# A fused four-layer transformer kernel: an adapter's first matmul folded through (I + W0), two products token-major, tile 1 moved into the rounds

## The chip, the cores and the metric

The program runs on one NeuronCore of a Trainium2 chip (trn2). The metric is the device time of one execution in microseconds. Engines: PE (TensorE), DVE (VectorE), ACT (ScalarE), POOL (GpSimd), SP (SyncE, which only issues DMAs).

## What is computed

x has 2 batches of 1024 tokens of width 256, fp32. Four residual layers follow each other, each with weights that a batch picks by an index:

```
x = x + (x @ W0[subj].T + b0[subj])
x = x + (LN(x + relu(x @ W1[lang] + b1) @ W2[lang] + b2) * gamma[lang] + beta[lang])
x = x + (gelu(x @ fc1.T + fc1_b) @ [fc2 ; experts[exp]].T + bias)
x = x + LoRA-MLP(x): relu(x @ wi'.T) @ wo'.T, wi' and wo' = base + 2 * low-rank terms of subj
```

W0 is 256x256, W1 256x64, W2 64x256, fc1 and wi 1024x256, fc2 and wo 256x1024.

## The kernel before

Tokens go in four tiles of 512 (two per batch). Activations lie feature-major: 128 partitions of features (K = 2 halves) by 512 tokens. Every fp32 operand is split into a high part (`_hi`, the rounding to fp32r) and a low part (`_lo`, what is left), and a product is three matmuls (lines 589 to 591, `exact`): hi x hi, hi x lo, lo x hi. ACT makes high parts, DVE low parts, POOL low parts of some weights (`BY_POOL`). Weights are loaded in pieces (fc1_0, fc1_1, fc2_0, ..., wo_1), turned on PE (line 594) and split.

`PLAN` is one list of stages; each engine walks it and does its part of each stage, in order, with semaphores between them. Ahead of round 0 stands a list written by hand. Then come 64 rounds, 8 for each of the 8 phases (layer 2 or 3 of one tile, `PHASES`): round g has up(g) (six matmuls into `hid_ps`), hid_lo(g-1) on DVE, extra stages placed by `put`, and down(g-2) (six matmuls into `acc`). At the end of a phase `res` adds `acc` to the residual on DVE, and after layer 2 ACT and DVE split the new x (res_hi, `res_lo`). An "up" of layer 3 waits for the hid_lo two rounds back, one of layer 2 for ACT's `hid`.

The stages of a tile in layers 0 and 1, before: x_in (turn, split), l0 (x @ W0, 12 matmuls), x1 (DVE: + b0 + x), x1_hi, x1_lo, l1a (six matmuls), h1 (ACT, relu, twice), h1_lo, l1b, s (DVE: + b2 + x1), ln_in (PE turns s to token-major), statistics on DVE up to `var_eps` (lines 1005 to 1010), `rstd` on POOL (line 1111), ln_norm (half on DVE, half on ACT), ln_out (PE turns back), x2 (DVE: gamma, + x1 + beta), x2_hi, x2_lo. Tile 0 runs wholly and tile 1 up to l1a ahead of round 0. The small PSUM results of all stages share areas (`make_areas`): areas 0 and 1 are the two halves of `pairs`, 2 and 3 are `hid_ps` and `acc`, used only ahead of round 0; a stage waits until the last one in its area is read (`drained`). LoRA's terms go through lora_a, lora_b_wi, lora_b_wo, then w_lora (product), the merge on DVE with the turned weights, and w_split (ACT, POOL). SP issues the loads in its own order; a piece waits for its slot of `raw`.

## Time and profile before

| | |
|---|---|
| median of 3 runs | 249.98 us (249.68 to 250.07) |
| profiled execution | 252.15 us, span of its instructions 250.5 us |
| PE busy | 237.6 us (95%), 1094 matmuls |
| DVE, ACT, POOL busy | 144.0, 120.5, 50.1 us |
| first matmul of round 0 | 36.56 us into the span |
| mean granted clock of TensorE | 0.986 of full |

Times in the trace count from the first instruction of the span. "Busy" leaves out waiting, and an engine that is not the last to arrive may idle at no cost. Rows of one engine overlap a little, since an instruction starts before the last one is written out.

### The profile page before, as it was taken

The numbers are of one execution on the slowest core, as the hardware profiler recorded it, in microseconds if no ns is written. First come the engines' busy times: TensorE is split into PE (matmuls) and PEld (weight loads), VectorE is DVE, ScalarE is ACT, GpSimd is POOL, SyncE is SP. The second block draws the span as 40 slices with busy tenths as digits, with TensorE's granted clock in tenths as the row PEclk, the third lists the DMA queues.
The fourth block names the chain that finished last, engine by engine and source line by source line (L and its number), as shares of the span: only waits on it lengthen the run. The fifth ranks groups of instructions, "written<-read, shape, count | busy, mean of one in ns | idle before, by whom it ended". The sixth has DMA issues, their size and how long they took to land.

```text
span 250.5 us, 3064 instructions
## 1 busy us (share of the span) xinstructions
PE 237.6 (95%) x1094; PEld 189.4 (76%) x1094; DVE 144.0 (57%) x213; ACT 120.5 (48%) x191; POOL 50.1 (20%) x41
## 2 busy tenths in 40 slices
PE   7699679999899999999999999999999999999993
PEld 6576656878678887888888787788888888888882
DVE  0554996567399987974294558844654552226222
ACT  3637668385757383353465382434455531221111
POOL 3220923225020743010070000100033330000000
PEclk9679999999999999999999999999999999999999
DMA  5772519328300000000032000000050000004102
GB/s 140 209 229 84 142 51 247 47 41 175 89 3 3 0 0 0 3 0 0 0 47 40 0 0 3 3 0 0 0 80 6 0 1 3 0 0 62 22 3 84
DMA packets 29934, 11.36 MB, mean 45 GB/s; under 512 B 23239, under 2 KB 28831, under 8 KB 29919
## 3 DMA queue, kind: packets, MB, share of 16 engines
q1 hardware_dynamic: 29726, 11.16, 19.2%
q8 instruction: 9, 0.15, 0.2%
q14 instruction: 7, 0.05, 0.1%
q0 software_dynamic: 192, 0.01, 0.0%
HBM read 9.06 MB, written 2.10 MB: 45 GB/s over the span
## 4 chain that ended last, share of the span: by engine, by line
PE 87%; DVE 5%; ACT 2%; DMA 2%; SPq 1%; issue 1%; POOL 0%; ACTq 0%
PE hid_ps L589 13%; PE hid_ps L590 12%; PE hid_ps L591 12%; PE acc L589 12%; PE acc L590 12%; PE acc L591 12%; PE pairs L594 6%; DMA x_tok<-in_x_dram 2%; PE pairs L589 2%; PE pairs L591 2%; PE pairs L590 2%; PE pairs L699 1%; DVE shift L1016 1%; DVE lb L1039 1%; ACT lb L890 1%
## 5 line engine op out<-in xcount | busy, mean ns | idle before, releaser
L918 ACT ACTIVATE hid_hi<-hid_ps 128x512 fp32r<-128x512 f32 x32 | 19.1, 596 | 51.3 <-PE hid_ps L591 51.3
L1063 DVE SCALAR_TENSOR_TENSOR hid_lo<-hid_ps,hid_hi 128x512 fp32r<-128x512 f32 x32 | 22.0, 687 | 33.7 <-ACT hid_hi L918 33.7
L913 ACT ACTIVATE hid_hi<-hid_ps,bias 128x512 fp32r<-128x512 f32 x32 | 22.0, 687 | 39.4 <-PE hid_ps L591 39.2
L939 DVE TENSOR_TENSOR hid_lo<-hid,hid_hi 128x512 fp32r<-128x512 f32 x32 | 28.2, 885 | 14.7 <-ACT hid L916 14.7
L589 PE MATMUL acc<-hid_hi,fc_hi 128*128 128x512 f32 x64 | 26.3, 411 | 0.1
L589 PE MATMUL acc<-hid_hi,wo_hi 128*128 128x512 f32 x64 | 25.6, 399 | 0.0
L589 PE MATMUL hid_ps<-res_hi,fc_hi 128*128 128x512 f32 x64 | 25.4, 398 | 0.0
L589 PE MATMUL hid_ps<-res_hi,wi_hi 128*128 128x512 f32 x64 | 25.4, 396 | 0.0
L590 PE MATMUL hid_ps<-res_lo,fc_hi 128*128 128x512 f32 x64 | 25.3, 395 | 0.0
L591 PE MATMUL acc<-hid_hi,fc_lo 128*128 128x512 f32 x64 | 25.3, 395 | 0.0
L590 PE MATMUL acc<-hid_lo,fc_hi 128*128 128x512 f32 x64 | 25.3, 395 | 0.0
L590 PE MATMUL hid_ps<-res_lo,wi_hi 128*128 128x512 f32 x64 | 25.2, 394 | 0.0
L591 PE MATMUL hid_ps<-res_hi,fc_lo 128*128 128x512 f32 x64 | 25.2, 394 | 0.0
L591 PE MATMUL hid_ps<-res_hi,wi_lo 128*128 128x512 f32 x64 | 25.2, 394 | 0.0
L590 PE MATMUL acc<-hid_lo,wo_hi 128*128 128x512 f32 x64 | 25.2, 394 | 0.0
L591 PE MATMUL acc<-hid_hi,wo_lo 128*128 128x512 f32 x64 | 25.2, 394 | 0.0
L916 ACT ACTIVATE hid<-hid_ps,bias 128x512 f32<-128x512 f32 x32 | 21.8, 681 | 0.0
L939 DVE TENSOR_TENSOR res_lo<-res,res_hi 128x512 fp32r<-128x512 f32 (+1 forms) x20 | 19.3, 988 | 2.7 <-ACT res_hi L923 2.1
L1104 POOL TENSOR_TENSOR wi_lo<-merged,wi_hi 128x1024 fp32r<-128x1024 f32 x4 | 9.9, 2464 | 34.5 <-ACT wi_hi L902 34.5
L589 PEld LDWEIGHTS acc<-hid_hi,fc_hi 128*128 128x128 f32 x64 | 12.0, 188 | 3.5 <-issue 1.2
L589 PEld LDWEIGHTS hid_ps<-res_hi,wi_hi 128*128 128x128 f32 x64 | 12.0, 187 | 3.3 <-DVE hid_lo L1063 0.3
L589 PEld LDWEIGHTS hid_ps<-res_hi,fc_hi 128*128 128x128 f32 x64 | 12.0, 188 | 3.2 <-ACT hid L916 0.4
(126 smaller groups left out, 417.9 us busy)
## 6 DMA issues: line engine op xcount, KB each, us to landing
raw<-in_L_cond_fc_w_dram SPq DMA_DIRECT2D x3, 512.0 KB, 5.0
out_dram<-out_tok SPq DMA_DIRECT2D x24, 64.0 KB, 2.0
x_tok<-in_x_dram SPq DMA_DIRECT2D x2, 512.0 KB, 4.0
raw<-in_L_cond_wi_dram SPq DMA_DIRECT2D x2, 512.0 KB, 4.1
raw<-in_L_cond_wo_dram SPq DMA_DIRECT2D x2, 512.0 KB, 5.3
x_tok<-in_x_dram SPq DMA_DIRECT2D x16, 64.0 KB, 2.4
raw<-in_L_cond_weight_dram SPq DMA_DIRECT2D x2, 256.0 KB, 2.9
raw<-in_L_cond_fc_w_dram SPq DMA_DIRECT2D x2, 256.0 KB, 3.8
```

The lines of the kernel that those rows point to most:

```text
L589: mm(dst, w_hi, a_hi, start=start, stop=False)
L590: mm(dst, w_hi, a_lo, start=False, stop=False)
L591: return mm(dst, w_lo, a_hi, start=False, stop=stop)
L594: return nc.tensor.transpose(dst, source, ident[0:source.shape[0], 0:source.shape[0]])
L699: last = mm(dst[:, c * TOKENS:(c + 1) * TOKENS], w2_both[0:A, c * P:(c + 1) * P], h1_lo[:], start=False, stop=True)
L890: fn(lb[:, at:at + n * P].rearrange("r (p j) -> r j p", j=n), source[0:3 * RANK2, 0:n * P].rearrange("r (j p) -> r j p", j=n), ACT.Copy, s ...
L913: fn(dst, hid_ps[:, arg % 2], ACT.Gelu, bias=bias_fc1(j)).then_inc(hid_hi_s, 1)
L916: fn(hid[:, n % 2], hid_ps[:, arg % 2], ACT.Gelu, bias=bias_fc1(j)).then_inc(hid_full, 1)
L918: fn(dst, hid_ps[:, arg % 2], ACT.Relu).then_inc(hid_hi_s, 1)
L939: return v.tensor_tensor(lo, whole, hi.bitcast(F32), ALU.subtract)
L1063: v.scalar_tensor_tensor(out=hid_lo[:, s], in0=hid_ps[:, arg % 2], scalar=0.0, in1=hid_hi[:, s].bitcast(F32), op0=ALU.max, op1=ALU.subtrac ...
L1104: return g.tensor_tensor(lo, whole, hi.bitcast(F32), ALU.subtract)
```

## The change

1. W0 gets the unit matrix added to its diagonal (`w_diag`, DVE), so l0 gives x + x @ W0 at once and the copy of x and stage x1 go. b0 is no longer added there.
2. l1a no longer waits for x1: its weight is (I + W0) @ W1, computed on PE in plain fp32 (`w_fold`, eight passes, and b0 @ W1 in one column), split by ACT and DVE; it multiplies x itself, and the bias of h1 is b1 + b0 @ W1. `first_loads` (W1 twice, b0, b1 in two halves) is issued by ACT ahead of its first copy in batch 0, by SP after round 0's place in batch 1.
3. l0 and l1b come out token-major: x and h1 are the stationary operands in blocks of 128 tokens, the weights move, 256 columns at a time. b0 + b2 enters l1b by rows of ones in h1_lo (`row_loads`, `w_bias`). ln_in goes. ACT copies l0's result (`x1_copy`); s, the statistics, `centre` ((s - mean) * gamma) and `x2_tok` (* rstd + x1) run on DVE in place in x_tok, token-major, four instructions of 128x256 each for the last two; ln_norm, x2_base and the old x2 go. After ln_out ACT and DVE split straight from PSUM with b0 + beta as bias, and ACT writes the whole x2 behind that. Tiles 2 and 3 are turned in place, without xt.
4. Order: tile 1's l1a, h1, l0, l1b and the rest stand in rounds 1 to 6, the turns of fc2_1, fc1_1, wi_0 and wi_1 in rounds 0, 1, 6 and 7 and no longer ahead of round 0. x_in(1) stays ahead. Layer-1 stages of tiles 2 and 3 stand in rounds 15 to 22 and 29 to 36, with fewer rounds between l1b and ln_out. fc2_1 is split by DVE instead of POOL. Areas go to whichever is free first.

```
-KEEP_WARM = 4, 0
+KEEP_WARM = 6, 0
...
-    plan = [("x_in", 0), ("w_plain", w0_), ("x_in_lo", 0), ("w_hi", w0_), ("w_lo", w0_), ("x_copy", 0), ("x_in", 1),
...
+    plan = [("x_in", 0), ("b0", 0), ("w_diag", 0), ("x_in_lo", 0), ("w_fold", 0), ("w_plain", w0_), ("w_fold_lo", 0),
+            ("w_hi", w0_), ("w_lo", w0_), ("w_adapt", 0), ("l1a", 0), ("h1", 0), ("h1_lo", 0), ("l0", 0), ("x1_copy", 0), ("l1b", 0), ("s", 0),
+            ("bias", 0), ("w_plain", fc1_0), ("w_hi", fc1_0), ("stats", 0), ("w_lo", fc1_0), ("x_in", 1),
...
-        for name, at in (("x_in", 0), ("x_in_lo", 1), ("l0", 2), ("x1", 2), ("x1_hi", 3), ("x1_lo", 4), ("l1a", 5),
...
+        for name, at in (("x_in", 0), ("x_in_lo", 1), ("l1a", 2), ("h1", 2), ("h1_lo", 3), ("l0", 3), ("x1_copy", 3), ("l1b", 4), ("s", 4),
+                         ("stats", 4), ("centre", 5), ("x2_tok", 5), ("ln_out", 6), ("x2_hi", 6), ("x2_lo", 7), ("x2", 7)):
...
+    for at, piece in ((0, fc2_1), (1, fc1_1)):
+        for name in ("w_plain", "w_hi", "w_lo"):
+            put(at, name, piece)
+    for at, name in ((1, "l1a"), (1, "h1"), (1, "h1_lo"), (2, "l0"), (2, "x1_copy"), (2, "l1b"), (2, "s"), (3, "stats"), (3, "centre"), (4, "x2_tok"),
+                     (4, "ln_out"), (5, "x2_hi"), (5, "x2_lo"), (6, "x2")):
         put(at, name, 1)
     put(5, "lora_a", 0)
...
+BY_POOL = [(0, piece) for piece in ("fc1_0", "fc2_0", "fc1_1")]
...
+        def first_loads(q, subj, lang, b):
+            for half in range(2):
+                q.dma_start(w1_raw[:, :, half * A:(half + 1) * A],
+                            w1[bass.ds(lang, 1)].rearrange("a (k p) n -> p (a k) n", p=P)).then_inc(fold_loaded[b], 16)
+            q.dma_start(b0_raw[0:K, b, :], as_rows(b0[bass.ds(subj, 1)])).then_inc(b0_loaded[b], 16)
+            for half in range(2):
+                q.dma_start(b0_raw[K:K + 1, b, half * A:(half + 1) * A], b1[bass.ds(lang, 1)]).then_inc(b0_loaded[b], 16)
...
+                elif name == "w_fold":
+                    slot = raw[:, SLOT[(arg, "w0")]]
+                    pe.wait_ge(fold_loaded[arg], 16 * 2)
+                    pe.wait_ge(diag_added, arg + 1)
+                    for k in range(K):
+                        for c in range(K):
+                            mm(dst[:, k * P:(k + 1) * P], slot[:, c * D + k * P:c * D + (k + 1) * P], w1_raw[:, c],
+                               start=c == 0, stop=c == K - 1)
+                    pe.wait_ge(b0_ready, arg + 1)
+                    for c in range(K):
+                        last = mm(dst[:, TOKENS:TOKENS + 1], w1_raw[:, c], bias_of(arg, "b0", c), start=c == 0, stop=c == K - 1)
+                    last.then_inc(pair_full, 1)
...
+                elif name == "l1a":
+                    s = arg % RES_SLOTS
+                    pe.wait_ge(fold_lo, arg // PER_BATCH + 1)
+                    for k in range(K):
+                        pe.wait_ge(x_lo, K * arg + k + 1)
+                        last = exact(dst[:, 0:TOKENS], w1_hi[:, k], w1_lo[:, k], res_hi[:, s, k], res_lo[:, s, k],
+                                     k == 0, k == K - 1)
+                    last.then_inc(pair_full, 1)
                 elif name == "l0":
                     s = arg % RES_SLOTS
                     wait_plain(pe, (arg // PER_BATCH, "w0"))
-                    for k in range(K):
...
+                    for i in range(BLK):
+                        for k in range(K):
+                            pe.wait_ge(x_lo, K * arg + k + 1)
+                            x_block_hi, x_block_lo = (r[:, s, k, i * P:(i + 1) * P] for r in (res_hi, res_lo))
+                            mm(dst[:, i * D:(i + 1) * D], x_block_hi, w0_hi[:, k], start=i % 2 == 0 and k == 0, stop=False)
+                            mm(dst[:, i * D:(i + 1) * D], x_block_hi, w0_lo[:, k], start=False, stop=False)
+                            last = mm(dst[:, i * D:(i + 1) * D], x_block_lo, w0_hi[:, k], start=False,
+                                      stop=i % 2 == 1 and k == K - 1)
+                        if i == BLK // 2 - 1:
+                            last.then_inc(half_full, 1)
                     last.then_inc(pair_full, 1)
                 elif name == "l1b":
+                    pe.wait_ge(adapt_lo, 2 * (arg // PER_BATCH + 1))
+                    pe.wait_ge(ones_ready, 1)
                     pe.wait_ge(h1_hi_s, arg + 1)
-                    for c in range(K):
...
                     pe.wait_ge(h1_lo_s, arg + 1)
-                    for c in range(K):
...
+                    for i in range(BLK):
+                        mm(dst[:, i * D:(i + 1) * D], h1_hi[:, i * P:(i + 1) * P], w2_both[:], start=i % 2 == 0, stop=False)
+                        last = mm(dst[:, i * D:(i + 1) * D], h1_lo[:, i * P:(i + 1) * P], w2_bias[:], start=False,
+                                  stop=i % 2 == 1)
+                        if i == BLK // 2 - 1:
                             last.then_inc(half_full, 1)
-                    last.then_inc(pair_full, 1)
...
                     last.then_inc(pair_full, 1)
                 elif name == "ln_out":
                     if arg == 0:
                         for n in range(KEEP_WARM[0]):
                             keep_busy(dst)
-                    for i in range(BLK):
...
+                    pe.wait_ge(x2_tok_full, BLK * (arg + 1))
+                    for k in range(K):
+                        for i in range(BLK):
                             last = turn(dst[:, k * TOKENS + i * P:k * TOKENS + (i + 1) * P],
                                         x_tok[:, arg % 2, i, k * P:(k + 1) * P])
+                        if k == 0:
+                            last.then_inc(half_full, 1)
                     last.then_inc(pair_full, 1)
...
+            act.wait_ge(subj_loaded, 16)
+            act.wait_ge(idx_loaded, 32)
+            subj, lang = (act.value_load(idx[0:1, n * B:n * B + 1], min_val=0, max_val=table.shape[0] - 1)
+                          for n, table in ((0, w0), (1, w1)))
+            first_loads(act, subj, lang, 0)
...
+                elif name == "w_fold":
+                    source = pair(stage)
+                    act.wait_ge(pair_full, PAIR_NO[stage] + 1)
+                    if arg:
+                        act.wait_ge(pair_full, PAIR_NO[("l1a", arg * PER_BATCH - 1)] + 1)
+                    fn(w1_hi[:], source[:, 0:D].rearrange("p (k n) -> p k n", k=K), ACT.Copy).then_inc(fold_hi, 1)
+                    act.wait_ge(b0_ready, arg + 1)
+                    fn(bias_of(arg, "b1_fold"), source[:, TOKENS:TOKENS + 1], ACT.Identity, bias=bias_of(arg, "b1")).then_inc(fold_hi, 1)
...
+                elif name == "x1_copy":
+                    if arg:
+                        act.wait_ge(x2_tok_full, BLK * arg)
+                    for half in range(2):
+                        wait_bank(act, ("l0", arg), half)
+                        fn(x1_tok[:, half * BLK // 2:(half + 1) * BLK // 2],
+                           pair(("l0", arg))[:, half * TOKENS:(half + 1) * TOKENS].rearrange("p (i d) -> p i d", d=D),
+                           ACT.Copy).then_inc(x1_copied, 1)
                 elif name == "x2_hi":
-                    s = arg % RES_SLOTS
...
+                    b, s = arg // PER_BATCH, arg % RES_SLOTS
+                    act.wait_ge(bias_ready, (K + 1) * (b + 1))
+                    for k in range(K):
+                        wait_bank(act, ("ln_out", arg), k)
+                        fn(res_hi[:, s, k], pair(("ln_out", arg))[:, k * TOKENS:(k + 1) * TOKENS], ACT.Identity,
+                           bias=bias_of(b, "b0_beta", k)).then_inc(x2_hi, 1)
+                elif name == "x2":
+                    b, s = arg // PER_BATCH, arg % RES_SLOTS
+                    if arg >= RES_SLOTS:
+                        act.wait_ge(out_turned, K * (out_before(arg - RES_SLOTS) + 1))
+                    for k in range(K):
+                        act.wait_ge(x2_lo, K * arg + k + 1)
+                        fn(res[:, s, k], pair(("ln_out", arg))[:, k * TOKENS:(k + 1) * TOKENS], ACT.Identity,
+                           bias=bias_of(b, "b0_beta", k)).then_inc(x2_full, 1)
...
+                elif name == "w_diag":
+                    dve.wait_ge(raw_loaded[SLOT[(arg, "w0")]], 16)
+                    if arg == 0:
+                        dve.wait_ge(ident_ready, 1)
+                    blocks = raw[:, SLOT[(arg, "w0")], 0:K * (D + P)].rearrange("p (c n) -> p c n", c=K)[:, :, 0:P]
+                    v.tensor_tensor(blocks, blocks, ident[:].unsqueeze(1).to_broadcast([P, K, P]), ALU.add).then_inc(diag_added, 1)
+                elif name == "w_fold_lo":
+                    dve.wait_ge(fold_hi, 2 * arg + 1)
+                    subtract_high(w1_lo[:], pair(("w_fold", arg))[:, 0:D].rearrange("p (k n) -> p k n", k=K),
+                                  w1_hi[:]).then_inc(fold_lo, 1)
...
                 elif name == "s":
-                    b, s = arg // PER_BATCH, arg % RES_SLOTS
...
+                    half = BLK // 2
+                    for n in range(2):
+                        wait_bank(dve, ("l1b", arg), n)
+                        dve.wait_ge(x1_copied, 2 * arg + n + 1)
+                        v.tensor_tensor(x_tok[:, arg % 2, n * half:(n + 1) * half],
+                                        source[:, n * TOKENS:(n + 1) * TOKENS].rearrange("p (i d) -> p i d", d=D),
+                                        x1_tok[:, n * half:(n + 1) * half], ALU.add).then_inc(s_full, 1)
+                elif name == "stats":
                     if arg:
                         dve.wait_ge(rstd_ready, arg)
                     done = (2 * BLK + 1) * arg
                     for i in range(BLK):
-                        wait_bank(dve, stage, 2 * i // BLK)
-                        v.bn_stats(stats[:, i, :], source[:, i * D:(i + 1) * D]).then_inc(stat_step, 1)
+                        dve.wait_ge(s_full, 2 * arg + 2 * i // BLK + 1)
+                        v.bn_stats(stats[:, i, :], x_tok[:, arg % 2, i, :]).then_inc(stat_step, 1)
...
-                elif name == "ln_norm":
+                elif name == "centre":
+                    b = arg // PER_BATCH
+                    dve.wait_ge(gamma_loaded[b], 16)
+                    for i in range(BLK):
+                        v.scalar_tensor_tensor(out=x_tok[:, arg % 2, i, :], in0=x_tok[:, arg % 2, i, :],
+                                               scalar=mv[:, i, 0:1], in1=gamma_all[:, b], op0=ALU.subtract,
+                                               op1=ALU.mult).then_inc(centred, 1)
+                elif name == "x2_tok":
                     dve.wait_ge(rstd_ready, arg + 1)
-                    ps = pair(("ln_in", arg))
...
+                    for i in range(BLK):
+                        dve.wait_ge(centred, BLK * arg + i + 1)
+                        v.scalar_tensor_tensor(out=x_tok[:, arg % 2, i, :], in0=x_tok[:, arg % 2, i, :],
+                                               scalar=rstd[:, i:i + 1], in1=x1_tok[:, i],
+                                               op0=ALU.mult, op1=ALU.add).then_inc(x2_tok_full, 1)
                 elif name == "x2_lo":
-                    s = arg % RES_SLOTS
+                    b, s = arg // PER_BATCH, arg % RES_SLOTS
                     for k in range(K):
                         dve.wait_ge(x2_hi, K * arg + k + 1)
-                        subtract_high(res_lo[:, s, k], res[:, s, k], res_hi[:, s, k]).then_inc(x2_lo, 1)
+                        v.scalar_tensor_tensor(out=res_lo[:, s, k], in0=pair(("ln_out", arg))[:, k * TOKENS:(k + 1) * TOKENS],
+                                               scalar=bias_of(b, "b0_beta", k), in1=res_hi[:, s, k].bitcast(F32),
+                                               op0=ALU.add, op1=ALU.subtract).then_inc(x2_lo, 1)
...
```

PE around the start of round 0. Before (`raw` are weights being turned, `ident` alone is a keep-busy product, `xt` is ln_in, `x_tok` ln_out, res with w is l1a of tile 1):

```order
L594 MATMUL hid_ps<-ident,raw 128x128 x8
L594 MATMUL pairs<-ident,raw 128x128 x8
L594 MATMUL acc<-ident,raw 128x128 x8
L598 MATMUL pairs<-ident 128x128 x4
L594 MATMUL pairs<-ident,x_tok 128x128 x8
...
L589 MATMUL pairs<-res_hi,w_hi 128x512
...
L594 MATMUL pairs<-ident,raw 128x128 x8
L589 MATMUL hid_ps<-res_hi,fc_hi 128x512
```

Turns of fc1_1 and fc2_1 (two of the three with `raw`) and l1a of tile 1 stand ahead of round 0 (hid_ps). PE at the same place now:

```order
L636 MATMUL hid_ps<-ident,raw 128x128 x8
L636 MATMUL acc<-ident,x_tok 128x128 x8
L636 MATMUL hid_ps<-ident,raw 128x128 x8
L640 MATMUL pairs<-ident 128x128 x6
L636 MATMUL pairs<-ident,x_tok 128x128 x8
L631 MATMUL hid_ps<-res_hi,fc_hi 128x512
...
L633 MATMUL hid_ps<-res_hi,fc_lo 128x512
L636 MATMUL pairs<-ident,raw 128x128 x8
...
L636 MATMUL pairs<-ident,raw 128x128 x8
L631 MATMUL pairs<-res_hi,w_hi 128x512
```

Round 0 starts right behind ln_out; the turns of fc2_1 and fc1_1 and l1a of tile 1 stand behind its first matmuls.

DVE in rounds 33 to 35 (tile 3; res from acc is the layer-2 residual of tile 2, its bias with it, lb a LoRA factor). Before:

```order
L1039 SCALAR_TENSOR_TENSOR lb<-pairs,lb 32x2x128
L1075 SCALAR_TENSOR_TENSOR res<-acc,bias,res 128x512 x2
L1063 SCALAR_TENSOR_TENSOR hid_lo<-hid_ps,hid_hi 128x512
L939 TENSOR_TENSOR res_lo<-res,res_hi 128x1024
L1005 BN_STATS stats<-pairs 128x6 x4
L1008 BN_AGGR mv<-stats 128x2 x4
L1010 TENSOR_SCALAR var_eps<-mv 128x4
L1063 SCALAR_TENSOR_TENSOR hid_lo<-hid_ps,hid_hi 128x512
L1016 SCALAR_TENSOR_TENSOR shift<-mv,rstd 128x4
L1019 TENSOR_SCALAR x_tok<-pairs,mv,rstd 128x256 x2
L1063 SCALAR_TENSOR_TENSOR hid_lo<-hid_ps,hid_hi 128x512 x2
```

The residual sums come ahead of the statistics here, and two instructions normalise. DVE in these rounds now:

```order
L1062 TENSOR_TENSOR x_tok<-pairs,x_tok 128x512 x2
L1071 BN_STATS stats<-x_tok 128x6 x4
L1074 BN_AGGR mv<-stats 128x2 x4
L1076 TENSOR_SCALAR var_eps<-mv 128x4
L1104 SCALAR_TENSOR_TENSOR lb<-pairs,lb 32x2x128
L1142 SCALAR_TENSOR_TENSOR res<-acc,bias,res 128x512 x2
L1128 SCALAR_TENSOR_TENSOR hid_lo<-hid_ps,hid_hi 128x512
L1008 TENSOR_TENSOR res_lo<-res,res_hi 128x1024
L1082 SCALAR_TENSOR_TENSOR x_tok<-x_tok,mv,gamma_all 128x256 x4
L1090 SCALAR_TENSOR_TENSOR x_tok<-x_tok,rstd 128x256 x4
L1128 SCALAR_TENSOR_TENSOR hid_lo<-hid_ps,hid_hi 128x512 x2
```

The statistics stand ahead of the residual sums instead of behind them, and centre and x2_tok (eight instructions) stand where two normalising ones stood.

DVE in rounds 2 to 4 now (statistics, centre and x2_tok of tile 1, between the hid_lo's):

```order
L1062 TENSOR_TENSOR x_tok<-pairs,x_tok 128x512 x2
L1008 TENSOR_TENSOR hid_lo<-hid,hid_hi 128x512
L1071 BN_STATS stats<-x_tok 128x6 x4
L1074 BN_AGGR mv<-stats 128x2 x4
L1076 TENSOR_SCALAR var_eps<-mv 128x4
L1082 SCALAR_TENSOR_TENSOR x_tok<-x_tok,mv,gamma_all 128x256 x4
L1008 TENSOR_TENSOR hid_lo<-hid,hid_hi 128x512
L1090 SCALAR_TENSOR_TENSOR x_tok<-x_tok,rstd 128x256 x4
L1008 TENSOR_TENSOR hid_lo<-hid,hid_hi 128x512
L1097 SCALAR_TENSOR_TENSOR res_lo<-pairs,bias,res_hi 128x512 x2
L1008 TENSOR_TENSOR hid_lo<-hid,hid_hi 128x512
```

Before, two `xt` and then the statistics of tile 1 (read from pairs) stood between those hid_lo's, and two normalising instructions; now eight (centre, x2_tok) do.

## Rows read from the trace of the kernel before

**Rows 1.** The page: busy time by engine.
```profile
PE 237.6 (95%) x1094; PEld 189.4 (76%) x1094; DVE 144.0 (57%) x213; ACT 120.5 (48%) x191; POOL 50.1 (20%) x41
```

**Rows 2.** Windows ahead of round 0 and of the rounds (engines busy, clock, DMA).
```profile
0.00:36.56 36.56, 28.75 (x148) 23.00 (x149) 20.80 (x33) 20.11 (x35) 13.58 (x20) 0.91 0.51 146
36.56:245.30 208.74, 207.54 (x941) 165.57 (x939) 122.50 (x180) 99.26 (x155) 36.49 (x21) 1.00 0.14 26
```

**Rows 3.** The chain in order of time: start us, us, what.
```profile
14.00 0.43 PE hid_ps L589
...
60.95 0.23 PE acc L589
...
66.52 2.16 DVE lb L1039
...
81.60 0.49 PE pairs L668 x4
...
109.46 0.87 PE pairs L594 x8
```

**Rows 4.** Timeline of PE: start us, us, engine, line, what, idle time before.
```profile
1.66 3.36 PE L598 MATMUL acc<-ident 128*128 128x128 f32 x14 [1.66 <-POOL ident L1093]
...
8.98 1.97 PE L594 MATMUL pairs<-ident,x_tok 128*128 128x128 f32 x8 [1.88 <-DMA x_tok<-in_x_dram]
...
28.61 1.16 PE L598 MATMUL pairs<-ident 128*128 128x128 f32 x8 [0.47 <-DVE raw L1044]
...
63.76 1.04 PE L594 MATMUL pairs<-ident,raw 128*128 128x128 f32 x8
```

**Rows 5.** Timeline of ACT (first row) and of DVE.
```profile
23.86 1.01 ACT L841 ACTIVATE merged<-hid_ps 128x1024 f32<-128x1024 f32 x1
...
103.99 1.42 DVE L1005 BATCH_NORM_STATS2 stats<-pairs 128x6 f32<-128x256 f32 x4
...
105.86 0.17 DVE L1010 TENSOR_SCALAR var_eps<-mv 128x4 f32<-128x4 f32 x1
...
154.71 1.41 DVE L1075 SCALAR_TENSOR_TENSOR res<-acc,bias,res 128x512 f32<-128x512 f32 x2
...
157.25 1.23 DVE L939 TENSOR_TENSOR res_lo<-res,res_hi 128x1024 fp32r<-128x1024 f32 x1 [0.53 <-ACT res_hi L923]
...
161.63 1.00 DVE L1019 TENSOR_SCALAR x_tok<-pairs,mv,rstd 128x256 f32<-128x256 f32 x2
```

**Rows 6.** Timeline of SyncE's queue.
```profile
1.76 0.65 SPq L525 DMA_DIRECT2D idx<-in_itok_B_dram  x2
...
4.40 0.41 SPq L475 DMA_DIRECT2D x_tok<-in_x_dram  x1
...
5.84 0.27 SPq L429 DMA_DIRECT2D bias_raw<-in_L_cond_b_dram  x1
```

**Rows 7.** DMA issues: count, KB each, median us to landing.
```profile
bias_raw<-in_L_cond_b_dram POOLq DMA_DIRECT2D x2, 0.2 KB, 2.1
```

**Rows 8.** Windows of one microsecond, PE alone.
```profile
8.00:9.00 1.00, 0.02 (x1) 0.87 0.52 119
...
15.00:16.00 1.00, 1.00 (x4) 0.72 1.09 258
```

**Rows 9.** Timeline of DVE and POOL.
```profile
28.58 2.31 DVE L1016 SCALAR_TENSOR_TENSOR shift<-mv,rstd 128x4 f32<-128x4 f32 x1
...
48.23 1.39 POOL L1111 TENSOR_TENSOR rstd<-var_eps,mhalf 128x4 f32<-128x4 f32 x1 [7.60 <-DVE var_eps L1010]
...
81.18 2.90 DVE L939 TENSOR_TENSOR hid_lo<-hid,hid_hi 128x512 fp32r<-128x512 f32 x1
...
92.91 0.68 DVE L939 TENSOR_TENSOR res_lo<-res,res_hi 128x512 fp32r<-128x512 f32 x1
...
93.33 2.52 POOL L1104 TENSOR_TENSOR wo_lo<-merged,wo_hi 128x1024 fp32r<-128x1024 f32 x1 [0.89 <-ACT wo_hi L902]
...
93.51 2.89 DVE L939 TENSOR_TENSOR hid_lo<-hid,hid_hi 128x512 fp32r<-128x512 f32 x1
```

392 lines of the change are left out of this document (170 added, 222 removed).

## The prediction

> **What bounds the kernel now.** The page comes first: TensorE (PE) is busy for 237.6 of 250.5 us [rows 1]. The three stretches then say where it is not busy: before the first matmul of round 0 at 36.56 us it works 28.75 us, from there to 245.30 it works 207.54 of 208.74, and the end takes 5.20 [rows 2]. So from 36.56 on the time is PE's list of work, and each microsecond of work that the change moves into the rounds costs one, each wait of PE there costs what it lasts, and only an earlier start of round 0 (call it F, now 36.56) gives anything back. The sum has four terms: F, the work moved, the waits in the rounds, the clock.
>
> **Prices.** Matmuls 512 wide follow each other 0.234 us apart (twelve from 60.95 to the turn at 63.76, [rows 3, 4]), so a "down" or "up" of six is 1.40; four of 256 columns take 0.49 (0.1225 each), eight turns 0.87, and at the lower clock a 512-wide one 0.43 [rows 3]. Eight passes of plain fp32 products took 1.16 (0.145 each), fourteen at the start of the program 3.36 (0.24 each) [rows 4]. VectorE (DVE): four statistics 1.42, the whole from the first statistic to var_eps 2.04 (103.99 to 106.03), one hid_lo behind another some 0.6 (92.91 to 93.51, [rows 9]), two residual sums 1.35 in a row [rows 5]. The new `centre` and `x2_tok` (128x256, two SBUF inputs) are not in the trace: the statistics of the same width run 0.34 apart, the two normalisations with two scalars 0.46 apart [rows 5]; I take 0.41, between them, so 1.65 for four and 3.3 for the eight of a tile (2.7 to 3.7).
>
> **Work moved into the rounds.** The first list of orders shows four turns of weights (fc2_1, fc1_1, wi_0, wi_1) at 0.87, 3.5 in all, that stood ahead of round 0 and are now in it. Tile 1's l1a (1.40) and l0 (24 matmuls of 256, 2.95) go in too. l0 of tiles 2 and 3 changes from 12 x 0.234 to 24 x 0.1225 (+0.3 for both), l1b of three tiles from 4 x 0.234 to 8 x 0.1225 (+0.1), the fold of batch 1 adds 8 passes of 0.145 and four one-column ones (taken as 0.3): 1.45. Three `ln_in` turns go: -2.6. Sum **+7.1 us**. In the whole kernel PE's work hardly changes (four turns, 3.5, against two folds, 2.9, and 0.7 of narrower matmuls), so a gain could only come from idle time.
>
> **The start.** ScalarE (ACT) now reads two indices and issues five loads ahead of its first copy. The last index is issued at about 2.15 and a small load lands 2.1 later, 4.3; one read of an index costs SyncE 1.0 (4.81 to 5.84), two make 6.3; five issues at 0.49, 0.49 and three times 0.35 end at 8.3, and the last, issued at 8.0, lands at 10.1 [rows 6, 7]. PE waits there for b0 and b1, with x long turned. Then: turn of b0 10.3; fold, 8 passes at 0.24 and small ones, 12.5; high part on ACT, low part on DVE, about 1.0 with hand-overs, 13.5; l1a at the low clock, 6 x 0.43, 16.1. Before, the granted clock fell in the microsecond after 8 (0.87 on average), in which PE worked 0.02 us, and came back in that after 15 (0.72), some 6.7 us after work was taken up at 8.98 [rows 4, 8]; here it should come back near 16.8, so l0 has 3 matmuls at 0.215 and 21 at 0.1225: 19.3. l1b 20.3; the second half of `s` 0.85 later, 21.15; var_eps 2.04 later: 23.2, against 27.4 before. That is the change's gain so far: 4.2 us.
>
> What follows is where I expect it to be lost. POOL makes the low part of fc1_0 and then of fc2_0, 2.4 us each, and both become ready while DVE runs `centre` and `x2_tok`: ACT makes two copies of each, 0.9 apart [rows 5], behind the turn of fc1_0 (21.3) and three small steps for the bias, and converts x_in(1) in between, so they are ready near 23.6 and 26.6. The rows show what happens then: hid_lo at 81.18, a kind that takes 0.69 alone, took 2.90 beside such a piece, and the tiny `shift` of 28.58, four columns, 2.31 [rows 9]. And POOL gets in between two DVE instructions: at 93.33 it stood behind res_lo (92.91 to 93.59) and ran ahead of hid_lo, which ended at 96.40 [rows 9]. So eight instructions in a row do not shield each other, and both pieces go in front of the last of them: 23.2 + 3.3 + 4.8 = 31.3. From there the first half of `ln_out` (0.65), x2_hi 0.70 and x2_lo 0.75 give F = 33.4: **-3.2 us**. Bounds: 28.6 if POOL never holds DVE, 34.4 if it does so a third time.
>
> On that third time a page goes further than the row. The reciprocal root on POOL lasts 1.0 us as a rule and lasted 1.39 at 48.23, beside a hid_lo [rows 9], so it too seems to want what DVE has; whether it then keeps DVE out no row shows. The Trainium skill, page "SBUF — State Buffer", section "SBUF: two separate sides", says the pair of ports is an exclusive lock that the first of the two gets for its whole instruction. By it the root, too, would hold DVE for 1.0 wherever `centre` follows var_eps, the second rival below; the sum leaves that out.
>
> **Waits in the rounds.** PE takes its list in order, so it stands at `ln_out` until all four `x2_tok` are done.
> - Round 4 (tile 1; third list of orders): between l1b and `ln_out` PE has two downs and two ups, 5.6. DVE has s 0.85, hid_lo 0.6, statistics 2.05, centre 1.65, hid_lo 0.6, x2_tok 1.65: 7.4. Wait 1.8.
> - Round 21 (tile 2): again 5.6, against 0.85 + 2.05 + 0.6 + 3.3 = 6.8. Wait 1.2.
> - Rounds 34 and 35 (tile 3; second list of orders): PE has 5.8 with two small turns. DVE has s 0.85, statistics 2.05, lb 0.4, the two sums of res(3) 1.35, hid_lo 0.6, a wait for ACT's res_hi of 0.5, res_lo 1.2, centre and x2_tok 3.3: 10.25 [rows 5]. Wait 4.4, part of it already at down(32), which needs res(3).
> - Round 9: before, PE stood 1.12 us there, because lb was finished 4.9 us after its turn (63.76 to 68.68) while PE had a big turn, a down and an up [rows 3, 4]. Now only the down, the up and two small turns (3.0) lie between, and b0(1), which takes the same area, waits: 1.9, so 0.8 more.
>
> In the other rounds DVE's copies and merges lie, by the same prices, ahead of PE's need; SyncE's queue is longer, but its loads for batch 1 stand behind PE's work of round 1 and are wanted in rounds 7 to 15. I count nothing; without that cover it is a microsecond or two. Sum **+8.2 us** (4 to 12).
>
> **The clock.** In the start of the new kernel PE's last work before `ln_out` (turns and six keep-busy products) ends near 26.5; it then stands some 5 us, longer than the gap before 8.98, of 1.88 us, at which the granted clock fell to half [rows 4, 8]. So round 0 begins at 1.2 GHz, and if that again lasts 6.7 us of work, half of it is lost: **+3.3 us** (0 to 5, since the wait of rounds 34 and 35 can do it once more).
>
> **Sum.** -3.2 + 7.1 + 8.2 + 3.3 = +15.4. The profiled execution took 252.15 us (span 250.50 and 1.65 around it), 2.2 over the median of 249.98; all four terms are differences, so I add them to the median: **265.4 us**.
>
> **Rivals.**
> 1. *The clock stays up.* The six keep-busy products and the turns are enough. For it: before, PE was busy 28.75 us of 36.56 and at 28.61 still gave keep-busy products in 0.145 each, so the gaps ahead of that had cost no clock [rows 2, 4]. Against: the gap ahead is 5 us in one piece, the one that did cost it 1.88. -3.2 + 7.1 + 8.2 = +12.1: 262.1 us. 16%.
> 2. *The root holds DVE too* (the page's rule, priced by the 1.0 above): 1.0 each in the start, in round 4 and in rounds 34 and 35. 268.4 us. 11%.
> 3. *POOL waits until DVE's eight instructions are through.* Against it stand the two rows above. F = 28.6, no fall of the clock, waits as before: -8.0 + 7.1 + 8.2 = +7.3: 257.3 us. 14%.
> 4. *Faster: VectorE keeps up.* Should `centre` and `x2_tok` and their hand-overs be so short that DVE's chain behind l1b fits into PE's 5.6 us at every tile and is not held in the start, the waits at `ln_out` go, F is 28.6, and b0(1) waits no more than now: -8.0 + 7.1 = -0.9, and down to -2 if ACT's loads start a microsecond earlier: 248.5 us. It decides once the eight instructions cost under about 0.2 us each, half the statistics of the same width; in rounds 34 and 35 not even that is enough. 11%.
> 5. *The change doesn't do what it says*, the work is moved but round 0 starts no earlier, because its other waits (fc2_0's area, the low part of fc1_0) come last. F stays, and the clock falls as forecast: +7.1 + 8.2 + 3.3 = +18.6: 268.6 us. 3%.
>
> **How the numbers follow.** Forecast as above 40%; rivals 16, 11, 14, 11 and 3%; 5% for an early F with waits of a few tenths to half of those above, 250 to 255, of which 4% lie within 0.2% of before. The range of 253.5 to 270 holds the forecast's case, the first three rivals and the fifth with their bounds, and the upper end of the last case: 84% and a little. About 0.2% (0.5 us) is what a measurement can tell from no change: faster 11%, same 4%, slower 85%.
>
> **What would show it.** In the profile after: first hid_ps matmul near 33.4; var_eps of tile 0 near 23; the DVE rows of `centre` or `x2_tok` with two of over 2 us; granted clock 0.5 in a stretch after F; PE idle at the turns of x_tok released by DVE x_tok, about 1.8, 1.2 and 3.4, and at the sum of res(3) about 1; PE busy in total within 1 us of before once the clock is allowed for. The prediction is wrong in its core if F is under 30, or if PE stands less than 4 us in the rounds.

## The result and the profile after

The changed kernel takes 271.75 us (median of 4 runs, 270.91 to 271.94), the one before 250.02 beside it: a ratio of 1.086 (95% interval 1.084 to 1.089), so 8.6% slower. The forecast said slower, 265.4, with 270.0 as the upper end; the measured time is 1.75 us outside it. The profiled execution took 271.59 us, its span 269.9, against 252.15 and 250.5 before.

The page after, busy time by engine, where [rows 1] had PE at 237.6:

```profile
PE 242.1 (90%) x1154; PEld 199.2 (74%) x1154; DVE 139.9 (52%) x216; ACT 117.2 (43%) x184; POOL 50.0 (19%) x42
```

Windows of all engines ahead of round 0 and in the rounds, then of the three stretches of the rounds in which the granted clock was low (columns as in [rows 2]):

```profile
0.00:37.22 37.22, 22.12 (x123) 19.80 (x123) 15.84 (x29) 13.77 (x26) 13.21 (x21) 0.82 0.52 147
37.22:264.60 227.38, 218.66 (x1024) 178.51 (x1024) 123.26 (x187) 102.22 (x157) 36.77 (x21) 0.98 0.13 26
```

```profile
37.22:41.00 3.78, 3.78 (x13) 3.09 (x14) 1.84 (x3) 2.11 (x4) 0.00 (x0) 0.53 0.00 0
78.00:82.00 4.00, 4.00 (x12) 2.96 (x10) 2.75 (x6) 1.06 (x1) 0.00 (x0) 0.57 0.06 14
177.00:181.00 4.00, 3.77 (x14) 3.38 (x15) 2.78 (x5) 1.38 (x2) 0.00 (x0) 0.57 0.00 0
```

The first matmul of round 0 is at 37.22 (36.56 before), so the start gives nothing back. In the rounds PE works 218.66 of 227.38 us; before it was 207.54 of 208.74 [rows 2]. The last three windows carry the clock: 3.78, 4.00 and 3.77 us of work at 0.53, 0.57 and 0.57 lose 1.8, 1.7 and 1.6 us, 5.1 together. Before, the clock was 1.00 all through the rounds. What PE waited for is in the list of its waits (what it waited for, us in total, times, longest):

```profile
PE pairs L636 <- DVE x_tok L1090: 10.4, 4, 4.5
PE hid_ps L636 <- DMA b_raw<-in_L_cond_b_dram: 6.9, 1, 6.9
...
PE pairs L636 <- DVE lb L1104: 1.6, 1, 1.6
...
PE acc L631 <- DVE res L1142: 1.1, 1, 1.1
```

Four waits for `x2_tok` come to 10.4: 4.54 ahead of round 0, then 1.67, 1.06 and 3.13 for tiles 1, 2 and 3. The second row is new. The table sets all terms beside the forecast; measured values are differences of the two spans.

| term | forecast | measured | from |
|---|---|---|---|
| first matmul of round 0 | -3.2 | +0.7 | 37.22 - 36.56 |
| work in the rounds | +7.1 | +6.0 | 218.66 - 207.54 - 5.1 |
| waits in the rounds | +8.2 | +7.5 | 8.72 idle, before 1.20 |
| clock in the rounds | +3.3 | +5.1 | the three windows |
| end | 0 | +0.1 | 5.30, before 5.20 |
| sum | +15.4 | +19.4 | 269.9 - 250.5 |

The start, in PE's timeline:

```profile
13.60 0.26 PE L636 MATMUL hid_ps<-ident,b_raw 3*128 3x3 f32 x1 [6.87 <-DMA b_raw<-in_L_cond_b_dram]
13.80 2.08 PE L678 MATMUL acc<-w_raw,raw 128*128 128x128 f32 x8
...
28.34 1.50 PE L640 MATMUL pairs<-ident 128*128 128x128 f32 x12
34.38 1.97 PE L636 MATMUL pairs<-ident,x_tok 128*128 128x128 f32 x8 [4.54 <-DVE x_tok L1090]
37.22 0.76 PE L631 MATMUL hid_ps<-res_hi,fc_hi 128*128 128x512 f32 x1 [0.86 <-DVE res_lo L1097]
```

and in those of DVE and POOL:

```profile
21.70 0.68 DVE L1008 TENSOR_TENSOR h_lo<-h,h_hi 64x512 fp32r<-64x512 f32 x1 [2.87 <-ACT h L925]
...
26.81 0.17 DVE L1076 TENSOR_SCALAR var_eps<-mv 128x4 f32<-128x4 f32 x1
26.89 1.67 DVE L1082 SCALAR_TENSOR_TENSOR x_tok<-x_tok,mv,gamma_all 128x256 f32<-128x256 f32 x4
28.48 5.85 DVE L1090 SCALAR_TENSOR_TENSOR x_tok<-x_tok,rstd 128x256 f32<-128x256 f32 x4
```

```profile
27.13 1.15 POOL L1182 TENSOR_TENSOR rstd<-var_eps,mhalf 128x4 f32<-128x4 f32 x1 [7.10 <-DVE var_eps L1076]
28.27 4.99 POOL L1175 TENSOR_TENSOR fc_lo<-merged,fc_hi 128x1024 fp32r<-128x1024 f32 x2
```

The chain of waits has the load that this hangs on (start us, us, what):

```profile
8.68 4.88 DMA b_raw<-in_L_cond_b_dram
...
13.60 0.26 PE hid_ps L636
```

PE stood 6.87 us until the last half of b1 had landed. ACT had issued it by 8.68, 0.7 later than forecast; it landed at 13.56, 4.9 us after that, where I had taken 2.1 from [rows 7]. So the turn of b0 comes 3.3 late (13.60 against 10.3), 2.8 of it by the landing, and the chain keeps about that distance: var_eps ends at 26.98 against 23.2, 3.8 late. `centre` takes 1.67 for its four, as priced, but `x2_tok`, the same shape, 5.85 (two of its four 2.58 and 2.56), and beside it lie POOL's two pieces, 4.99 in a row. Behind var_eps two smaller errors cancel: the last `x2_tok` ends 7.35 later where 8.1 was forecast, and round 0 starts 2.9 after that where 2.1 was, mostly because the first half of `ln_out` ran at the low clock. That the whole term is off by just the delay of var_eps is in part luck.

Of the miss of 6.35 us in the median, 4.0 are this sum (19.4 against 15.4). The other 2.3 come from adding a difference of spans to the median: the profiled execution before was 2.2 above its median, that of after 0.2 below it.

### The profile page after: what moved, and what is told of

The parts are those of the page before. It is cut to its first block, busy times and chain, and to the rows that moved or that the text cites. A ratio compares the mean times of both kernels' runs of the same rounds, so it can differ in the third digit from the quotient of the medians.

```text
span 269.9 us, 3220 instructions
## 1 busy us (share of the span) xinstructions
PE 242.1 (90%) x1154; PEld 199.2 (74%) x1154; DVE 139.9 (52%) x216; ACT 117.2 (43%) x184; POOL 50.0 (19%) x42
## 4 chain that ended last, share of the span: by engine, by line
PE 76%; DVE 13%; ACT 3%; DMA 3%; issue 2%; ACTq 1%; SPq 0%
PE acc L631 10%; PE hid_ps L631 10%; PE acc L633 10%; PE acc L632 10%; PE hid_ps L633 10%; PE hid_ps L632 10%; PE pairs L636 4%; DVE x_tok L1090 4%; DVE stats L1071 2%; DVE x_tok L1082 2%; DMA b_raw<-in_L_cond_b_dram 2%; PE pairs L742 1%; PE pairs L744 1%; PE pairs L743 1%; PE pairs L631 1%
## 5 line engine op out<-in xcount | busy, mean ns | idle before, releaser
L1008 DVE TENSOR_TENSOR hid_lo<-hid,hid_hi 128x512 fp32r<-128x512 f32 x32 | 29.1, 908 | 15.0 <-ACT hid L985 14.9
L631 PE MATMUL hid_ps<-res_hi,fc_hi 128*128 128x512 f32 x64 | 26.5, 415 | 0.9 <-DVE res_lo L1097 0.9
L631 PE MATMUL acc<-hid_hi,wo_hi 128*128 128x512 f32 x64 | 26.2, 409 | 1.1 <-DVE res L1142 1.1
L631 PE MATMUL acc<-hid_hi,fc_hi 128*128 128x512 f32 x64 | 26.5, 414 | 0.0
L632 PE MATMUL hid_ps<-res_lo,fc_hi 128*128 128x512 f32 x64 | 26.1, 408 | 0.0
L633 PE MATMUL hid_ps<-res_hi,fc_lo 128*128 128x512 f32 x64 | 26.0, 407 | 0.0
L636 PE MATMUL pairs<-ident,x_tok 128*128 128x128 f32 x40 | 7.9, 364 | 10.4 <-DVE x_tok L1090 10.4
L631 PEld LDWEIGHTS hid_ps<-res_hi,fc_hi 128*128 128x128 f32 x64 | 12.6, 197 | 4.2 <-issue 1.2
L631 PEld LDWEIGHTS acc<-hid_hi,wo_hi 128*128 128x128 f32 x64 | 12.3, 193 | 4.3 <-issue 1.5
L636 PEld LDWEIGHTS pairs<-ident,x_tok 128*128 128x128 f32 x40 | 6.5, 188 | 11.8 <-issue 7.1
```

Source lines behind the costliest of these rows:

```text
L631: mm(dst, w_hi, a_hi, start=start, stop=False)
L632: mm(dst, w_hi, a_lo, start=False, stop=False)
L633: return mm(dst, w_lo, a_hi, start=False, stop=stop)
L636: return nc.tensor.transpose(dst, source, ident[0:source.shape[0], 0:source.shape[0]])
L1008: return v.tensor_tensor(lo, whole, hi.bitcast(F32), ALU.subtract)
```

## Experiments

The theory: four costs, POOL holding DVE ahead of round 0, DVE's chain being too long for the places given to `ln_out`, the clock falling after PE's long waits, and small loads landing late behind big ones. Each experiment takes one away; the kernel before measured 249.96 to 250.68 beside them.

**POOL held back.** One line in POOL's program, ahead of its low parts of fc1_0, fc2_0 and fc1_1:

```
+                    pool.wait_ge(x2_tok_full, BLK)
                     pool.wait_ge(plain_copied, n + 1)
```

> The changed kernel with one more wait: POOL begins the low parts of fc1_0, fc2_0 (and fc1_1) only when all four x2_tok of tile 0 are done. Theory (POOL's pieces of 2.4 us hold DVE's SBUF instructions): the four x2_tok take 1.66 in place of 5.85 us and end near 30.2, PE's gap there is under 1 us, so the granted clock stays at 1.00; x2_lo reads PSUM, so it keeps its 0.75, and round 0 starts near 32.2 in place of 37.22. 271.75 - 5.0 - 1.8 (first ups at full clock) = 265. If x2_lo and x_in_lo(1) are then held instead: round 0 at 34.5 to 36, 268 to 270. Rival (x2_tok is slow because of something else, the loads into SBUF or its own operands): x2_tok stays at 5 to 6 us and the time at 271 to 273.

Measured 265.98 us (ratio 1.061, 1.055 to 1.067), 5.8 less. DVE, then POOL:

```profile
29.16 1.67 DVE L1090 SCALAR_TENSOR_TENSOR x_tok<-x_tok,rstd 128x256 f32<-128x256 f32 x4
32.36 1.41 DVE L1097 SCALAR_TENSOR_TENSOR res_lo<-pairs,bias,res_hi 128x512 fp32r<-128x512 f32 x2 [1.53 <-ACT res_hi L940]
33.68 1.28 DVE L1008 TENSOR_TENSOR res_lo<-acc,res_hi 128x512 fp32r<-128x512 f32 x2
...
41.58 1.93 DVE L1008 TENSOR_TENSOR h_lo<-h,h_hi 64x512 fp32r<-64x512 f32 x1 [2.49 <-ACT h L925]
```

```profile
30.91 4.71 POOL L1175 TENSOR_TENSOR fc_lo<-merged,fc_hi 128x1024 fp32r<-128x1024 f32 x2 [1.94 <-DVE x_tok L1090]
40.57 2.40 POOL L1175 TENSOR_TENSOR fc_lo<-merged,fc_hi 128x1024 fp32r<-128x1024 f32 x1 [4.96 <-ACT merged L907]
```

The start of round 0 in PE's timeline, and the window ahead of it (columns as in [rows 2]):

```profile
33.36 0.47 PE L631 MATMUL hid_ps<-res_hi,fc_hi 128*128 128x512 f32 x1 [1.39 <-POOL fc_lo L1175]
```

```profile
29.00:33.36 4.36, 2.62 (x22) 2.22 (x21) 2.83 (x7) 3.45 (x6) 2.45 (x2) 1.00 0.37 97
```

`x2_tok` is back at 1.67, the clock stays at 1.00 ahead of round 0, and round 0 starts at 33.36 in place of 37.22 (it waits 1.4 for POOL's piece of fc1_0, which now ends later). The holding by POOL is shown. The same rows show its limit: `res_lo` at 32.36 and 33.68 has one input in PSUM and keeps its 0.7 and 0.64 each beside POOL's pieces, while h_lo at 41.58, both inputs in SBUF, takes 1.93 (0.68 when alone, at 21.70 in the changed kernel's rows).

**The small loads, first try.** `first_loads` with the order of its loads turned round:

```
         def first_loads(q, subj, lang, b):
-            for half in range(2):
-                q.dma_start(w1_raw[:, :, half * A:(half + 1) * A],
-                            w1[bass.ds(lang, 1)].rearrange("a (k p) n -> p (a k) n", p=P)).then_inc(fold_loaded[b], 16)
             q.dma_start(b0_raw[0:K, b, :], as_rows(b0[bass.ds(subj, 1)])).then_inc(b0_loaded[b], 16)
             for half in range(2):
                 q.dma_start(b0_raw[K:K + 1, b, half * A:(half + 1) * A], b1[bass.ds(lang, 1)]).then_inc(b0_loaded[b], 16)
+            for half in range(2):
+                q.dma_start(w1_raw[:, :, half * A:(half + 1) * A],
+                            w1[bass.ds(lang, 1)].rearrange("a (k p) n -> p (a k) n", p=P)).then_inc(fold_loaded[b], 16)
```

> The changed kernel with ACT issuing the three loads of b0 and b1 ahead of the two of W1. Theory A (a small load issued behind SP's big ones of 7.5 to 9.4 us waits for their packets): b0 and b1, issued from 6.2 to 7.2, land by 9.5; W1, issued by 8.4, lands 2.6 to 3.5 later, so the fold starts at 11 to 12 in place of 13.87 and the time falls by 2 to 3 us, to 269 to 270. Rival B (what is issued last on ACT's queue lands at 13.5 whatever it is, since all 16 DMA engines are full until then): W1 lands at 13 to 13.5, no gain: 271 to 272.

Measured 272.25 us (1.090, 1.086 to 1.093): no gain. PE's timeline:

```profile
9.22 0.22 PE L636 MATMUL hid_ps<-ident,b_raw 3*128 3x3 f32 x1 [2.49 <-DMA b_raw<-in_L_cond_b_dram]
14.32 2.08 PE L678 MATMUL acc<-w_raw,raw 128*128 128x128 f32 x8 [4.87 <-DMA w_raw<-in_L_cond_W_dram]
```

b0 and b1 were turned at 9.22, but now W1, issued last, by 8.2, landed at 14.3. Rival B holds: in both orders the load that stands last is the late one.

**The small loads, second try.** In SyncE's program, ahead of gamma, fc2_0, x of tile 1 and fc1_1:

```
+            sp.wait_ge(b0_loaded[0], 16 * 3)
+            sp.wait_ge(fold_loaded[0], 16 * 2)
             gamma_loads(sp, lang[0], 0)
```

> The changed kernel with SyncE waiting for b0, b1 and W1 before it issues gamma, fc2_0, x of tile 1 and fc1_1 (now issued from 7.5 to 9.4 us). Theory (ACT's small loads are late, because these 1.7 MB are served at the same time): the last of b1, issued at 8.7, lands near 10.8 in place of 13.56, and the fold starts near 11: 2.8 us earlier, 269. The chain behind it must then not be held by the later loads (fc2_0 is wanted at 27). Rival (the load of a few bytes is slow whatever SyncE does, or the queue of ACT is): the fold starts at 13.5 again, 271.5 to 272.5.

Measured 268.71 us (1.073, 1.069 to 1.077), 3.0 less. SyncE issues gamma at 10.25 in place of 7.48 (its queue, then the chain of waits with the last half of b1), and PE turns b0 at 10.14:

```profile
10.25 0.37 SPq L468 DMA_DIRECT2D gamma_all<-in_L_cond_gamma_dram  x1
```

```profile
8.79 1.30 DMA b_raw<-in_L_cond_b_dram
```

```profile
10.14 0.26 PE L638 MATMUL hid_ps<-ident,b_raw 3*128 3x3 f32 x1 [4.30 <-DMA b_raw<-in_L_cond_b_dram]
...
34.06 0.76 PE L633 MATMUL hid_ps<-res_hi,fc_hi 128*128 128x512 f32 x1 [0.86 <-DVE res_lo L1099]
```

Windows of this kernel and of the changed one around the last issues of ACT; the last three numbers are the granted clock, the share of time that the DMA engines were busy, and GB/s:

```profile
8.00:10.50 2.50, 0.36 (x2) 0.35 (x3) 0.80 (x2) 1.15 (x3) 1.95 (x4) 0.52 0.33 77
```

```profile
5.00:9.00 4.00, 1.73 (x9) 1.33 (x7) 0.42 (x1) 0.04 (x1) 1.49 (x4) 1.00 0.89 272
9.00:14.00 5.00, 0.40 (x2) 0.38 (x3) 1.29 (x2) 1.15 (x3) 0.95 (x2) 0.60 0.79 235
```

The DMA engines were at 0.33 there, in the changed kernel at 0.79 to 0.89. So the loads of 1.7 MB that were served at the same time made the small one late; without them it lands 1.3 us after its issue in place of 4.9. The fold starts 3.5 us earlier, round 0 3.2 (34.06).

**The clock.** `KEEP_WARM` from 6 to 36, then to 20:

```
-KEEP_WARM = 6, 0
+KEEP_WARM = 36, 0
```

> The changed kernel with 36 keep-busy products ahead of ln_out of tile 0 in place of 6, 30 x 0.125 = 3.75 us more, in PE's gap of 4.54 us. Theory (the idle stretch of 4.5 us lets the granted clock fall): the clock stays at 1.00 from 34 to 41; PE worked 5.1 us there at half speed, so 2.6 us come back: 269.2. Rival (the clock falls for another reason than the gap): half clock again from 34, 271.5 to 272.

> The changed kernel with 20 keep-busy products in place of 6. 36 of them held the clock but took 8.2 us (0.228 each, two passes each, not one as I had counted), so that ln_out was 2.4 us late; 20 take 4.6, end near 33 and leave ln_out where it was. If the clock then stays up: -2.6 us from the stretch of 34 to 41, 269.2. If the shorter gap of 1.4 us is enough to let it fall: 271.7.

Measured 271.02 us (1.083, 1.080 to 1.087) and 269.87 (1.072, 1.065 to 1.079). Windows of the changed kernel and of the one with 20:

```profile
34.00:41.00 7.00, 5.75 (x21) 4.70 (x22) 3.02 (x5) 3.60 (x6) 0.00 (x0) 0.52 0.09 25
```

```profile
29.00:34.00 5.00, 4.61 (x42) 4.42 (x40) 5.00 (x3) 1.94 (x2) 4.90 (x2) 1.00 0.38 88
34.00:41.00 7.00, 4.68 (x28) 3.94 (x29) 3.59 (x7) 4.54 (x7) 0.00 (x0) 1.00 0.19 53
```

With PE at work for 4.61 of the 5 us ahead of `ln_out` the clock is 1.00 behind it, where it was 0.52. With 36 it stayed up too, but the products ran 2.4 us past `x2_tok`, which ate the gain; I had priced one at 0.125 where it is 0.228. With 20, 1.9 us come back of the 2.6 forecast. That the idle stretch is what lowers the clock is shown for this place: of the changed kernel and its variants with one edit, the six in whose profiles PE waits some 4.5 us there have the fall behind it, the three in which it waits 1.4 us or less have none. In the rounds the changed kernel's timeline shows the waits ahead of 57.90, 77.47 and 177.23:

```profile
57.90 1.06 PE L636 MATMUL pairs<-ident,x_tok 128*128 128x128 f32 x8 [1.67 <-DVE x_tok L1090]
...
77.47 0.22 PE L636 MATMUL pairs<-ident,b_raw 3*128 3x3 f32 x1 [1.62 <-DVE lb L1104]
...
177.23 1.90 PE L636 MATMUL pairs<-ident,x_tok 128*128 128x128 f32 x8 [3.13 <-DVE x_tok L1090]
```

The clock was low behind the second and the third (windows above) and 1.00 behind the first, though that wait is a little longer than the second. Nor does the second do it each time: in the profiles of the kernels with 36 products and with the early turn of fc2_1 (below) PE stands the same 1.62 us there, and the clock stays at 1.00. The windows behind the first wait in the changed kernel and behind the second in the one with 36:

```profile
57.00:62.00 5.00, 4.10 (x22) 3.54 (x23) 1.36 (x3) 0.72 (x2) 0.00 (x0) 1.00 0.33 68
```

```profile
78.00:82.00 4.00, 4.00 (x17) 3.05 (x18) 3.32 (x6) 1.49 (x3) 0.00 (x0) 1.00 0.21 57
```

So the length of such a wait does not decide alone, and one profile of a kernel does not show what its other executions do. What decides was not tried.

**The order of the rounds.** `ln_out` and what follows later, the batch-1 fold later, tile 3's statistics behind the residual sums:

```
+        late = {2: {"ln_out": 7, "x2_hi": 7, "x2_lo": 8, "x2": 8}, 3: {"stats": 5, "centre": 6, "x2_tok": 6, "ln_out": 8, "x2_hi": 8, "x2_lo": 9, "x2": 9}}[tile]
-            put(first + at, name, tile)
+            put(first + late.get(name, at), name, tile)
...
-                     (4, "ln_out"), (5, "x2_hi"), (5, "x2_lo"), (6, "x2")):
+                     (5, "ln_out"), (6, "x2_hi"), (6, "x2_lo"), (7, "x2")):
...
-    put(9, "b0", 1)
-    put(10, "bias", 1)
+    put(10, "b0", 1)
+    put(11, "bias", 1)
...
-    put(11, "w_fold", 1)
-    put(11, "w_fold_lo", 1)
+    put(12, "w_fold", 1)
+    put(12, "w_fold_lo", 1)
...
+                    pool.wait_ge(rstd_ready, 2 + arg)
                     pool.wait_ge(la_hi, arg + 1)
```

The last line, in POOL's lora_a, is in all kernels that move these places; the root it waits for stands ahead of it in POOL's own list.

> The changed kernel with ln_out and what follows it one round later for tiles 1 and 2, two rounds for tile 3 (its statistics one round later, behind the residual sums), b0 and the fold of batch 1 one round later. Theory (PE waits there for DVE's chain, and two of the waits make the clock fall): the waits of 1.67, 1.62, 1.06, 1.13 and 3.13 us go, and the half-clock stretches at 78 and 177 (1.7 us lost in each) with them: 271.75 - 8.6 - 3.4 = 259.8, PE idle in the rounds under 1 us in all. Rival (the waits only move to the next stage, x2_lo or an area that is not read out yet): half of them stay, 264 to 267.

Measured 264.04 us (1.056, 1.053 to 1.060), 7.7 less, where the theory had 12: at the near end of the rival's range. Its list of waits:

```profile
PE pairs L636 <- DVE x_tok L1090: 4.5, 1, 4.5
...
PE hid_ps L631 <- DVE hid_lo L1128: 1.3, 3, 0.7
...
PE acc L631 <- DVE res L1142: 1.0, 1, 1.0
...
PE pairs L678 <- DVE raw L1109: 0.9, 1, 0.9
PE pairs L636 <- DVE raw L1109: 0.8, 1, 0.8
```

The waits for `x2_tok` in the rounds are gone (4.5 is the one ahead of round 0), and so are the two falls of the clock, but 4.0 us of new ones came behind DVE's other work: hid_lo, the residual sums, two weight copies. A second order was to mend these (x2_hi, x2_lo and x2 of tile 1 a round earlier, `lora_b_wi` at 7 ahead of the turn of wi_1, tile 3 from round 28 with its x2_tok one place later, `lora_b_wo` of batch 1 at 36):

> The changed kernel with the order of the first experiment on the rounds mended where it still waited (4.2 us: weight copies on DVE behind x2_lo of tile 1, the residual sums behind LoRA's factor, hid_lo beside tile 3's chain): x2_hi and x2_lo of tile 1 one round earlier than there, LoRA's first factor a round earlier and the turn of wi_1 behind it, tile 3 from round 28. If PE's waits in the rounds are only a matter of where DVE's chain lies, under 1.5 us of them stay: 261.3 or less. If DVE is short of time in rounds 6 to 10 whatever the order, 3 to 4 us stay, 263 to 264.

Measured 263.25 us (1.054, 1.049 to 1.060), which can't be told from the first. Its profiled span is 1.6 shorter (260.6 against 262.2), 0.8 of that in an earlier round 0, and its waits in the rounds sum to 3.3 (hid_lo 1.4, lb_rep 1.0, a weight copy 0.9). So at this step the waits mostly moved on, and the rival was the better forecast.

**Work back ahead of round 0.** The turn of fc2_1 ahead of `ln_out`, with two keep-busy products in place of six:

```
-            ("w_plain", fc2_0), ("w_hi", fc2_0), ("centre", 0), ("w_lo", fc2_0), ("x2_tok", 0), ("ln_out", 0), ("x2_hi", 0),
+            ("w_plain", fc2_0), ("w_hi", fc2_0), ("w_plain", fc2_1), ("centre", 0), ("w_lo", fc2_0), ("x2_tok", 0), ("ln_out", 0), ("x2_hi", 0),
...
-        for name in ("w_plain", "w_hi", "w_lo"):
+        for name in ("w_plain", "w_hi", "w_lo")[piece == fc2_1:]:
```

> The changed kernel with PE's turn of fc2_1 ahead of ln_out of tile 0, in place of four keep-busy products, and no longer in round 0. Theory (work in the rounds costs its length, work ahead of ln_out is hidden by DVE's chain): 0.9 to 1.2 us less, 270.7. Rival (nothing is gained, because round 0 then waits for the copies of fc2_1): 271.5 to 272.

Measured 270.40 us (1.081, 1.077 to 1.085), 1.35 less. In the changed kernel the turn stood in the low stretch, from 39.91 to 41.12, 1.2 us; ahead of `ln_out`, in place of keep-busy products, it is covered: PE waits there 4.57 us, in the changed kernel 4.54. So a turn in the rounds costs its length. The profiled execution, 269.5 us, is the fastest of the four and the one above whose clock stays up in round 9.

**All together.** The edits of POOL, SyncE, the second order of the rounds and the turn of fc2_1 at once, and on PE:

```
                 if name == "b0":
+                    if arg == 0:
+                        for n in range(12):
+                            keep_busy(dst)
                     pe.wait_ge(b0_loaded[arg], 16 * 3)
```

> All at once: POOL waits for x2_tok, SyncE holds the big loads back, the turn of fc2_1 ahead of ln_out, the mended order of the rounds, and 12 keep-busy products while PE waits for b0. From the single effects: 271.75 - 5.8 (POOL) - 10.4 (order, of which 1.7 is clock) - 2.8 (loads) - 1 (turn) - 1 (clock in the fold) = 250.8, with round 0 at 29 to 30 and PE idle in the rounds under 2 us. Above 254 something that is hidden now has come out (fc2_0 or fc1_1 not there in time).

Measured 253.18 us (1.010, 1.006 to 1.015), with round 0 at 28.82. The four effects as measured (5.8, 3.0, 8.5 and 1.35) come to 18.7, or 253.1: they add up to what was measured, and nothing is left that the products at b0 brought. The 250.8 of the expectation counted 10.4 for the order, which had brought 8.5. Five waits, 4.5 us together, were left in the rounds, and for the next kernel the places were moved once more: fc2_1 split ahead of round 0, `lora_a` at 4, the fold of batch 1 at 13 and its W0 at 14, x2_tok of tile 2 at 21, statistics of tile 3 at 33, LoRA's two factors of batch 1 at 37 and 39, no keep-busy products ahead of `ln_out`.

> combo1 without keep-busy products ahead of ln_out, with fc2_1 split right behind x2_hi and x2_lo of tile 0, LoRA's A factors one round earlier, the fold and W0 of batch 1 one round later, x2_tok of tile 2 and the statistics of tile 3 one round later, and LoRA's second factors at rounds 37 and 39. combo1 (253.18) still waited 1.25 (fc2_1's low part), 1.04 (lb_rep), 0.86 (weight copy ahead of the fold) and 1.4 us (hid_lo) in the rounds and lost 1.1 us to the clock; of these 5.6 us I expect 4 back, and 0.5 from an earlier round 0: 248.5 to 249.5, at or just under the kernel before (250.1). If the waits move on again: 251 to 252.

Measured 249.36 us (median of 10), ratio to before 0.9935 (0.989 to 0.998). One wait of over 0.4 us was left in the rounds. Last edit:

```
-    put(37, "lora_b_wi", 1)
+    put(28, "lora_b_wi", 1)
```

> combo2 with LoRA's first factor of batch 1 in round 28 in place of 37. Its only wait over 0.4 us in the rounds was 1.8 us at round 39, where the factor takes ACT 2.3 and then DVE 2.2 us in series and hid_lo is queued behind it; in a layer-2 phase an up does not wait for hid_lo. If that is the whole of it: 1.8 us less, 247 to 247.6, ratio to before near 0.988. If the wait comes back in round 28 or 30: 248.5 to 249.5 as combo2.

Measured 248.02 us (median of 8), ratio 0.989 (0.984 to 0.994). The wait at round 39 is gone, but one came in round 30, at 136, where l1a of tile 3 waits for the low part of x_in(3), queued on DVE behind the factor. It is the first row in the list of waits, and the only one of over 0.4 us in the rounds:

```profile
PE pairs L633 <- DVE res_lo L1013: 1.7, 1, 1.7
```

The times alone do not set this kernel apart from the one before it, as the two intervals overlap.

The last kernel has the two LoRA steps one round earlier:

```
-    put(25, "lora_a", 1)
-    put(28, "lora_b_wi", 1)
+    put(24, "lora_a", 1)
+    put(27, "lora_b_wi", 1)
```

> combo3 with LoRA's first factor of batch 1 in round 27 in place of 28 and its A factors in round 24 in place of 25. combo3 has one wait of over 0.4 us left in the rounds, 1.74 us at 136: l1a of tile 3 waits for the low part of x_in(3), queued on DVE behind the factor (2.13 on ACT, then 2.26 on DVE). One round earlier is 2.8 us earlier, so the wait goes: 1.7 us less, 246.3 to 246.8, ratio near 0.983. If the factor then stands behind POOL's lb_rep in round 27 instead, a wait of 1 us at the turn of lb_rep and 247.5 to 248.

Measured 246.84 us (median of 6), ratio to before 0.986 (0.981 to 0.991): 1.4% under the kernel before and some 9% under the changed one, with the same arithmetic. The interval lies wholly under 1, though it again overlaps that of the kernel one step earlier. PE's timeline and the windows of the rounds:

```profile
10.28 0.22 PE L638 MATMUL hid_ps<-ident,b_raw 3*128 3x3 f32 x1 [1.13 <-DMA b_raw<-in_L_cond_b_dram]
...
26.91 0.47 PE L633 MATMUL hid_ps<-res_hi,fc_hi 128*128 128x512 f32 x1 [1.28 <-DVE res_lo L1102]
```

```profile
26.50:240.00 213.50, 212.83 (x1019) 174.25 (x1020) 121.09 (x189) 100.97 (x158) 38.81 (x23) 1.00 0.15 30
```

Round 0 starts at 26.91, 9.65 us earlier than before, and PE is idle 0.7 of the 213.5 us from 26.5 on, at a clock of 1.00. The rounds, from round 0's first matmul to 239.45, are 212.5 us long where they were 208.7 [rows 2], so 3.8 of the 9.65 are given back there, in work that stood ahead of round 0 before.

## Why the prediction missed, point by point

- **Direction and mechanism.** Slower by waits at `ln_out`, by work moved into the rounds and by the clock: shown, by the waits' rows and by the kernels that take each away.
- **The failed step: the start.** "A small load lands 2.1 later" was the median of two loads [rows 7] that POOL issued from 6.99 on; in the kernel before the DMA engines were busy for 0.79, 0.52 and 0.38 of the three microseconds from 7 on, so the traffic was about to end, while here their share was 0.79 from 9 to 14 (window above). Here the last half of b1 took 4.9, 2.8 more, and with an issue 0.7 late var_eps was 3.8 late, which turned the term from -3.2 to +0.7. I took over the duration without asking what else would be in flight.
- **POOL ahead of DVE.** Forecast: 4.8 us between the eight instructions; measured 4.2 (5.85 against 1.67). Confirmed by the kernel in which POOL waits. The sentence of the Trainium skill ("SBUF — State Buffer", "SBUF: two separate sides") that the port pair is locked for a whole instruction agrees with this, and so does what it adds, that an instruction with two SBUF inputs is among those concerned (0.7 us with one such input against 1.93 with two, above). That the third rival (POOL waits) fails is shown by the same rows.
- **The root holds DVE too** (second rival): no. Beside the root of 27.13 (1.15 us) the four `centre` of 26.89 took 1.67; for tile 1 they took 1.66 beside a root of 1.18, and for tile 2 they began while the root ran and took 1.67. DVE lost nothing in any of the three, though `centre` and the root both have their inputs in SBUF: for this small instruction the rule named in the prediction did not hold, and the measurement decides. The first two roots are 0.1 to 0.2 us longer than those of tiles 2 and 3 (1.02 and 1.01); whether they waited for DVE is not shown.
- **Waits in the rounds.** Forecast 1.8, 1.2, 0.8 more and 4.4; measured 1.67, 1.06, 0.5 more (1.62 for 1.12) and 4.3 (1.13 and 3.13). The best of the four terms.
- **Work moved.** 6.0 for 7.1: too high by 1.1; which of its small terms that is was not taken apart.
- **Clock.** As forecast at the start of round 0 (low from 34 to 41; the first rival, that it stays up, is out). Mis-sized: 5.1 for 3.3, since it fell twice more, once after rounds 34 and 35, which the bound allowed for, and once after the wait of 1.62 us in round 9, of which no step spoke (and behind which the clock does not fall in every profile, as seen above).
- **The addition to the median** cost 2.3. The start of the new kernel was priced at the low clock of the profiled execution before; its other executions need not have had it. The eight of combo3 show how far that goes: at a mean granted clock of 0.997 to 1.000 five of them took 247.6 to 248.1 us, at 0.991 one took 249.0, at 0.982 and 0.983 two took 250.4 and 250.7. The kernel before shows the same beside the experiments: at 0.993 it took 249.5 to 250.2, at 0.975 to 0.977 251.6 to 252.9. But its profiled execution has 0.986, at which another took 250.36, so the clock need not be the whole of its 2.2 us, and the rest stays open.
- **Faster** (the fourth rival): it was to decide at under 0.2 us for each of the eight instructions. They take 0.42, and the last kernel is faster all the same: what decides is whether the places in the order fit the durations, not how short they are.

## What to carry over

A removed step is worth what the next arrival allows. Here the matmul ahead of l1a went, but its place was taken by a fold that waits for loads of a few bytes, issued last behind megabytes; ask for each new load what else is in flight when it is issued, and hold back what is not wanted yet. When work of one engine goes over to another (VectorE here), its places in a hand-written order have to be set anew by the receiving engine's durations, which here paid most (8.5 us); the best-paid single line was one wait on POOL (5.8).

## What was not expected of the hardware

- A VectorE instruction with one input in PSUM is not slowed by a POOL piece of 2.4 us beside it (0.7 us at 32.36), one with two SBUF inputs is (1.93 for 0.68 us), and POOL's reciprocal root of four columns held up none of the `centre` beside it.
- A load of 256 bytes took 4.9 us beside 1.7 MB on another queue, 1.3 without.
- The clock fell after a wait of 1.62 us in one place and not after 1.67 us in another; in two other profiles it did not fall after that same 1.62 either.
